# One sequence's similarity weighing moved from GpSimd to VectorE, and three weight splits moved ahead

### What is the reference?

```python
# f = layernorm(x); sim = cosine similarities of ctx with its left neighbour, itself, its right neighbour
inp_unf = jnp.stack([f_pad[:, :, k:k + T] for k in range(K)], axis=2).reshape(B, C * K, T)
out = jnp.einsum('bit,oi->bot', inp_unf * att, w_flat)          # att = sim, repeated
x = x + jnp.tanh(g_xattn[0]) * out
h = jax.nn.relu(jnp.einsum('bsh,hi->bsi', hidden, up_w)) ** 2     # hidden = layernorm(x)
shared_out = jnp.einsum('bsi,ih->bsh', h, down_w)
moe_out = (hidden @ fc1_w @ expert_w) * (sum of the two largest of hidden @ gate_w)
x = x + jnp.tanh(g_ffn[0]) * layernorm(shared_out + moe_out @ fc2_w, ln_gamma, ln_beta)
```

### What was edited?

The first block's up half no longer ends with GpSimd weighing f of the next block's first sequence. VectorE does these three multiplications, after its last up row, and then the low halves of down rows 13 to 15 and the low halves of the weighed f, and only then the routing. On ScalarE the high halves of down rows 13 to 15 stand ahead of the high halves of f. The blocks after the first are as they were.

```diff
--- before.py
+++ after.py
@@ -561,7 +561,8 @@
                     products(m, j)
                     if first:
                         move_w2(*((0, 0), (0, 0), (0, 2), (2, 4))[j])
-                weigh(m, 0)
+                if not first:
+                    weigh(m, 0)
 
             def down_half(n, phase_a, first=False):
                 m = n + 1
@@ -703,6 +704,8 @@
                 if first:
                     for s in range(NR, NSLOT):
                         act.wait_ge(slot_out[s], 16 * ((UT - 1 - s) // NSLOT + 1))
+                    for c in DN_LATE:
+                        dn_split_hi(c)
                 if phase_a:
                     f_his(m, 0)
 
@@ -728,9 +731,6 @@
             def down_half(n, phase_a, first=False):
                 m = n + 1
                 for j in range(BB):
-                    if first and j == 0:
-                        for c in DN_LATE:
-                            dn_split_hi(c)
                     if phase_a:
                         if j < BB - 1:
                             std(LX, BB * m + j + 1)
@@ -1115,16 +1115,26 @@
                     if first:
                         for l in range(*W2_SPLIT.get(t, (0, 0))):
                             w2_split_lo(l)
+                if first:
+                    weigh_second()
+                    for c in DN_LATE:
+                        dn_lo(c)
+                    f_los(m, 0)
                 routing(n)
-                if phase_a:
+                if phase_a and not first:
                     f_los(m, 0)
+
+            def weigh_second():
+
+                dve.wait_ge(f_rdy, BB + 1)
+                dve.wait_ge(s_sem(1, 0), sims_loads(1, 0))
+                for k in T_ORDER:
+                    rows = s_of(1, 0)[k]
+                    dve.tensor_tensor(rows, f_b[0][:, k:k + T], rows, ALU.mult).then_inc(t_rdy, 1)
 
             def down_half(n, phase_a, first=False):
                 m = n + 1
                 for j in range(BB):
-                    if first and j == 0:
-                        for c in DN_LATE:
-                            dn_lo(c)
                     if phase_a:
                         if j < BB - 1:
                             x_stats(m, j + 1)
```

### What does the profiler show before the change?

How to read it: one execution, slowest core, us unless ns; L and a number is a source line. 1 busy time by engine, 2 the same in 40 slices (tenths; PEclk the granted TensorE clock), 3 DMA queues, 4 the chain that set the end, 5 groups by cost and what they waited for, 6 DMA issues and landing times.

```text
span 1006.5 us, 12367 instructions
## 1 busy us (share of the span) xinstructions
PE 948.0 (94%) x4562; PEld 441.6 (44%) x4562; DVE 484.1 (48%) x845; ACT 323.2 (32%) x441; POOL 324.5 (32%) x149
## 2 busy tenths in 40 slices
PE   2898799969999999999999999999999999999995
PEld 1346544434444444444444444444444444444442
DVE  6366588896466244455574244455574222221112
ACT  2457777553322112233332112233332112211111
POOL 4250224045954233033763333033763200001110
PEclk9899999979999999999999999999999999999998
DMA  8797797323234354423225244422225222200001
GB/s 347 206 312 262 296 384 279 113 80 105 85 96 139 106 180 152 143 90 84 58 93 144 99 160 152 141 92 84 59 90 145 77 94 102 84 1 7 15 21 42
DMA packets 63999, 131.28 MB, mean 130 GB/s; under 512 B 35266, under 2 KB 35394, under 8 KB 62658
## 3 DMA queue, kind: packets, MB, share of 16 engines
q1 hardware_dynamic: 62786, 126.07, 38.7%
q10 hardware_dynamic: 1152, 4.39, 1.2%
HBM read 105.09 MB, written 19.07 MB: 123 GB/s over the span
## 4 chain that ended last, share of the span: by engine, by line
PE 81%; DVE 9%; ACT 2%; DMA 2%; issue 2%; DVEq 2%; POOL 1%; SPq 0%; ACTq 0%; POOLq 0%
PE psS L1328 31%; PE psR L1278 18%; PE psS L1278 16%; PE psR L1338 8%; PE psP L1246 5%; PE psP L1259 2%; DVE ring L1055 1%; DVE s L893 1%; DVE hid L1106 1%; DVE s L897 1%; DMA sim_scratch<-simo 1%; PE psR L1384 1%; DMA sim_side<-sim_scratch 1%; DVEq L1092 1%; ACT hid L765 1%
## 5 line engine op out<-in xcount | busy, mean ns | idle before, releaser
L1328 PE MATMUL psS<-big,hid 128*128 128x512 f16 x1536 | 337.6, 381 | 8.9 <-issue 8.6
L1328 PEld LDWEIGHTS psS<-big,hid 128*128 128x128 f16 x1536 | 150.5, 98 | 191.4 <-issue 11.7
L1278 PE MATMUL psS<-xT,ring 128*128 128x512 f16 (+1 forms) x912 | 191.7, 370 | 3.0 <-DVE xT L1001 1.7
L1278 PE MATMUL psR<-xT,ring 128*128 128x512 f16 (+1 forms) x912 | 190.0, 368 | 0.0
L1278 PEld LDWEIGHTS psS<-xT,ring 128*128 128x128 f16 x912 | 89.8, 99 | 102.5 <-issue 4.8
L1278 PEld LDWEIGHTS psR<-xT,ring 128*128 128x128 f16 x912 | 89.2, 98 | 97.2
L517 POOL TENSOR_TENSOR y<-y,lgb 128x1024 f32<-128x1024 f32 x15 | 39.3, 2617 | 251.7 <-ACT y L655 251.7
L1019 DVE SCALAR_TENSOR_TENSOR y<-psR,rw,y 128x1024 f32<-128x1024 f32 x15 | 19.2, 1282 | 140.6 <-PE psR L1338 140.6
L1338 PE MATMUL psR<-w,lgb 128*128 128x512 f16 x384 | 85.5, 379 | 0.0
L488 POOL TENSOR_TENSOR sides<-scr 128x1024 f32<-128x1024 f32 x12 | 29.3, 2440 | 141.6 <-DMA scr<-in_ctx 141.6
L507 POOL TENSOR_TENSOR ring<-f_buf,ring 128x1024 f32<-128x1024 f32 x18 | 39.2, 2177 | 100.8 <-ACT f_buf L623 68.8
(11 more groups left out here) (196 smaller groups left out, 989.0 us busy)
## 6 DMA issues: line engine op xcount, KB each, us to landing
ring<-pair_scratch SPq DMA_DIRECT2D x60, 512.0 KB, 3.4
ring<-sim_scratch SPq DMA_DIRECT2D x18, 504.0 KB
big<-in_w_up SPq DMA_DIRECT2D x8, 1024.0 KB, 13.7
out_rows<-y SPq DMA_DIRECT2D x15, 512.0 KB, 3.0
hid<-in_w_down SPq DMA_DIRECT2D x14, 512.0 KB, 7.7
big<-in_w_down SPq DMA_DIRECT2D x14, 512.0 KB, 8.2
pair_scratch<-ring SPq DMA_DIRECT2D x12, 512.0 KB, 7.0
sim_side<-sim_scratch SPq DMA_DIRECT2D x11, 504.0 KB
```

The source lines that it names most:

```text
L1278: mm = pe.matmul(up_bank[t % NR][:, cols], rows[:, a, k, :], xT[:, k, b, cols], start=(k == 0 and a == 0 and b == 0), stop=(k == KB - 1 an ...
L1328: mm = pe.matmul(psS[:, HALF * h:HALF * h + HALF], hT[:, i, a, P * j:P * j + P], dn[:, i, b, HALF * h:HALF * h + HALF], start=(i == 0 and ...
```

### How fast was the old version?

| | us |
|---|---|
| median of 3 runs (lowest, highest) | 1007.38 (1007.09, 1008.39) |
| profiled execution, its time / its span | 1008.68 / 1006.5 |
| busy: TensorE, VectorE, ScalarE, GpSimd | 948.0, 484.1, 323.2, 324.5 |
| TensorE's idle time ahead of L1328, "issue" | 8.6, once |
| VectorE, one low half of a down row (L1049), one subtraction into hid (L1106), when nothing disturbs them | 1.28, 0.69 |
| store of an output tile, from issue to landing, median | 3.0 |

### Did it help?

About level: a run takes 0.32% less time than it did.

| | before | after |
|---|---|---|
| median, us (lowest to highest of 10 runs) | 1007.32 (1004.37 to 1008.66) | 1004.05 (1002.19 to 1005.53) |
| profiled execution, its time / span | 1008.68 / 1006.5 | 1004.58 / 1002.5 |

The ratio after to before is 0.9968, with a 95% interval of 0.9957 to 0.9978: 3.2 us less, between 2.2 and 4.3.

The account below looks back on a forecast made before the run. TensorE was taken to bound the kernel: it gains 5.7 us, waits some 2.5 us and keeps 3.2 us, so 1007.4 - 3.2 = 1004.2 us, range 1001.8 to 1006.3.

Parts of the forecast that it names:

- the products start 5.7 us sooner: At the first down product: without GpSimd's work beside VectorE, row 17's subtraction ends near 208.2, so products start some 5.7 us sooner.
- TensorE waits some 2.5 us: Ahead of ScalarE taking the second shared sum: TensorE gains 5.7 us, waits some 2.5 us for the store, keeps 3.2 us.
- one term: On VectorE's list before the second sequence's statistics: f low halves end near 226.2, routing near 228.6, next statistics near 232.
- The second half of the combination: In the first combination, behind the next statistics: starts at 232.9 instead of 236.04, 3.2 us sooner.
- The rival in the forecast: Conv waits for VectorE's longer queue, store moves little, waits lower the clock: 1008.4 us; no separate chance given.

### Why was the prediction right in its direction and size, and where it was off?

It was said that GpSimd's three multiplications make VectorE's low halves and the subtraction of row 17 slow, that this holds TensorE back 8.6 us ahead of the first down product, and that without them the products start 5.7 us sooner. **This is the main cause, and it is shown.** Measured from row 16's subtraction, which the change doesn't touch, the products start 5.7 us sooner; the wait is 1.23 us. With the same GpSimd multiplications put back into the changed kernel, for nobody, two low halves took 4.22 us (2.48 without them) and the subtraction 2.83 (0.68), TensorE waited 6.81 us, and the kernel took 1008.46 us against 1007.56 for the kernel before on the same chip: the gain was gone. Moving only the weighing to VectorE gave 1002.29 us (ratio to before 0.9956), moving only the late down rows 1007.71 us (1.0009), so the order of the late rows has no part in the gain.

The rows also show which VectorE instructions suffer. `big<-big,wsc`, `hid<-sim_side,hid` and `u_buf<-sides,u_buf` read two large SBUF operands and stretch; the same engine's `sim_side<-psR,sim_side`, with one operand in PSUM, and the statistics, with one operand, keep their 0.68 us (with GpSimd's multiplications put back) and 1.29 us (in the kernel before) beside GpSimd. The Trainium skill, "SBUF — State Buffer", Who interferes with whom, says that a VectorE instruction with two SBUF inputs contends with a GpSimd instruction that reads SBUF, and one with at most one SBUF input does not, outside the 2-port modes. By that rule, the trace agrees: 2.82 against 0.68 us, and 0.68 against 0.68.

It was said that TensorE won't keep the 5.7 us: the next statistics and the first combination behind them hang on VectorE's longer list, GpSimd's work and the first store hang on the combination, and TensorE waits some 2.5 us until ScalarE may take the second shared sum, keeping 3.2. **The mechanism was right; one term was mis-sized.** TensorE waits there 1.51 us. From the statistics' start to its release it is 44.28 us. With 3.8 us more of VectorE's passes ahead of the statistics this distance was 278.92 - 234.65 = 44.27 us, and the kernel took 1008.42 us (ratio to before 1.0017 instead of 0.9968): all of the 3.8 us showed. With GpSimd's multiplications put back, too, the release followed the statistics by 44.27 us.

The term that was off is the start of these statistics. The end of the routing, behind which they start, was put at 228.6 us, 0.3 sooner than they began before; measured from row 16's subtraction it came 24.07 us after it against 25.33, so 1.26 us sooner. VectorE's list lost 6.02 - 2.48 and 2.82 - 0.68, got 3.4 us of weighing, and waited or collided 1.9 us at the low halves of f, which had been foreseen. The routing had been priced at 2.5 us, as the trace of before shows it, but in that trace it ran beside a GpSimd row (its L1036 took 1.07 us); undisturbed it is 1.6 us. The second half of the combination, forecast to start 3.2 us sooner, ended 4.3 us sooner by the same measure (236.79 before, 233.79 after), and the store, 272.23 before and 269.25 after, came 4.25 us sooner.

So the two profiles give 4.5 us where 3.2 were forecast: 276.41 - 203.53 = 72.88 us from row 16 to TensorE's release before, 273.15 - 204.80 = 68.35 after. The profiled execution of the changed kernel had lost 1.27 us of it ahead of the stretch. The medians differ by 3.3 us, with an interval of 2.2 to 4.3.

That the median hit the forecast nearly exactly is partly chance. The forecast counted from one profile of the kernel before, in which TensorE's 72 products behind the long wait took 18.22 us; in the three other kernels with such a wait they took 17.1 to 17.6 us. With these durations the kernel before would release TensorE 0.6 to 1.1 us sooner, and the gain would be 3.4 to 3.9 us, by an estimate from these rows. That profile made the gain too large and the late statistics made it too small, and the two errors nearly cancel.

The rival in the forecast was that the convolution waits for VectorE's longer queue, that the store moves little, and that the new waits lower the clock and give all back. Two of its parts occurred: the convolution waited 0.66 us for VectorE's low half, and behind the new wait of 1.23 us the granted clock was 0.58 and 0.56 from 209 to 213 us, so that the 72 products took 17.30 us instead of the 15.70 that they take at full clock. But in the kernel before the clock was lower and for longer, 0.50 from 209 to 219 us, and the store came 4.25 us sooner, so the gain stayed.

Two things stay open. One is what an early TensorE is worth by itself. With GpSimd's multiplications only put off until the last hidden row was split, TensorE started as early as in the changed kernel, yet the statistics began no sooner than before (25.8 against 25.3 us after row 16). In the profile TensorE was still released 2.9 us sooner than before (70.02 against 72.88 us), while the median was 1006.86 us, ratio 1.0000 (0.9984 to 1.0017), so the gain of that kernel isn't shown. The changed kernel has its statistics 1.7 us sooner than that one (24.07 against 25.76) and its release as well (68.35 against 70.02), since its VectorE list got shorter, although it holds three multiplications more. The other is how much room VectorE's list had before. The one profile left it 3.3 us; with 3.9 us of passes added to the kernel before, the profile puts it at 2.6 us, and the median grew by 2.5 us (1.2 to 3.8).

### What carries over to other kernels?

An instruction that GpSimd runs off the critical path can hold the path all the same, through VectorE: look for VectorE rows of one form with two durations, and for a GpSimd row beside the longer one. Moving such work to VectorE itself can shorten VectorE's list, since 8.7 us of GpSimd rows cost it 5.7 us here and the three multiplications cost it 3.4. When an engine gets a head start, follow the next release that depends on another list (here a store 40.4 us behind VectorE's statistics, 27.5 us of it on GpSimd): the smaller of the two shifts, here 4.3 us against TensorE's 5.7, is about what stays, and durations read from rows that ran beside a contending engine should be priced undisturbed.

### What did the runs show of the hardware beyond that?

A short wait can lower the clock too. In the changed kernel with the longer VectorE list, waits of 2.84 and 2.39 us lay 32 us apart, and after the second the granted clock had a mean of 0.73 from 280 to 285 us, with 0.50 from 280 to 282, and cost 1.7 us (14.81 - 13.12). After a wait of the same 2.39 us in the kernel in which GpSimd weighs later it stayed at 1.00, 13.12 us. The 72 products after the first wait of the changed kernels, 1.23 or 1.24 us behind the small gate products, took 17.30 us in the changed kernel, with a granted clock of 0.58 and 0.56 from 209 to 213 us, and 15.70 us in the kernel in which only the weighing moved, with 1.00 throughout. So what a short wait costs in clock differs from one execution to the next, between the levels of 2.4 and 1.2 GHz. The Trainium skill, "TensorE: Matmul & The Clock Gate", What's actually happening, lists these two states of the clock, 1.2 and 2.4 GHz, and says that the place of the change between them varies from run to run; by the 15.70 and 17.30 us of the same 72 products, the traces agree on the second.

GpSimd loses time beside VectorE as well. In the kernel before, its three multiplications took 2.00, 3.33 and 3.32 us by the profile's rows, the last two with VectorE's stretched rows beside them; put off until the last hidden row was split, the same three took 2.00, 2.35 and 2.36 us.
